# Transformer with a gated and an expert feed-forward on one core: the stage behind the attention reordered, its bias moved

## The chip, the cores and the metric

One core of a Trainium2 chip runs the whole program. The engines are TensorE (PE; its weight loads are shown as PEld), VectorE (DVE), ScalarE (ACT) and GpSimd (POOL); SyncE (SP) only issues DMAs. The metric is the device time of one execution in microseconds (us), lower is better.

## What is computed

The input x is 2 x 2048 tokens of width 512. Four layers follow one another: a gated low-rank steering of x, a rotation of its columns, a transformer layer, and an expert feed-forward with a layer norm. The part that matters here is the transformer layer between its attention and its feed-forward:

```python
x = _ln(src) * (1.0 + scale) + shift
... # scores, bias, mask, softmax, ctx = probs @ v
x = x + (ctx @ Wo + bo)
h = _ln(x) * g2 + beta2
ff = _gelu2(h @ W1 + b1) @ W2 + b2
```

All of it is float32. Products are made as three matmuls of parts rounded to a shorter float (high times high, low times high, high times low), added up in PSUM.

## The kernel before, in words

The program is five passes with a barrier between them: `constants` (the small matrices, the mean of x, and the mask turned to bf16), `prepare` (layer norm, q, k, v, and the embedding x2 stored to DRAM), `attend` (the attention, about 2460 of the 4347 us), `mix` (the stage that is changed) and `feeds` (both feed-forwards).

In `mix` the 4096 tokens go in NG = 8 groups of GT = 4 tiles of 128 tokens. Each engine runs its own instruction stream in written order, and semaphores join them. For each group:

- SP loads the context (`ctx_in`, 128 x 4 x 512, one buffer) and four tiles of x2.
- `high` (ACT, L1341) rounds the context to `ctx_t0`, and `low` (DVE, L1372) takes the rest to `ctx_t1`, one instruction for each of C = 4 blocks of 128 columns of D over all 512 tokens.
- `product` (PE, L1320) makes 12 matmuls of 512 columns for each token tile into one of four banks `mix_op`.
- POOL adds the bias bo to each tile of x2 (L1286). Between these it loads and splits the weights of the first feed-forward (`Weights`, L1174, L1185, L1187).
- `normalise` (DVE) adds the product and x2 to x3 (L1383), takes statistics (L1385, L1387), and, once ACT has the square root (`deviations`, L1352), scales to `xn` (L1391, L1392). The four tiles follow one another.
- `turn_h` (PE, L1307) transposes xn, 16 transposes into two banks `mix_hp` in turn; `affine` (ACT, L1347) applies g2 and beta2 to each of the four blocks; SP stores them.

PE's order is: products of group g, then the turns of group g, then the products of group g+1. DVE's order is: four `low` of group g, then its four tiles. ACT's is: four `high` of group g, four `affine` of group g-1, four square roots of group g. Groups 1 to 7 are one loop body on the engines (SP's loop leaves out the last). PE waits for all five constant loads (Wo in two parts, bo, g2, beta2) before its first product.

Of the kernel before, what the change touches and what calls it, by code (L numbers as in the profile page):

```python
# [36 lines left out]
P = 128  # L37
# [82 lines left out]
def constants(k, i, keep, scr):  # L120
# [4 lines left out]
    with ExitStack() as ctx:  # L125
# [32 lines left out]
        ada_t = sb("ada_t", [2 * C, B * P])  # L158
        vtv, u_t, m_t = (sb(n, [R, R]) for n in ("vtv", "u_t", "m_t"))
# [45 lines left out]
        loads = [  # L205
            (b_ada_t[:], i.b_ada.rearrange("(f p) -> p f", p=P)),
# [12 lines left out]
        with nc.Block() as block:  # L219
# [35 lines left out]
            def _(pool):  # L255
# [13 lines left out]
                pool.wait_ge(shifts_set, 6)  # L269
                nc.gpsimd.affine_select(out=keep.eye[:], in_=keep.eye[:], compare_op=ALU.not_equal, fill=1.0,  # L270
# [17 lines left out]
            def _(dve):  # L288
# [8 lines left out]
                def multiply_angles():  # L297
                    dve.wait_ge(angles_loaded, 16 * len(angle_loads))
                    dve.wait_ge(shifts_set, 6)
                    link(nc.vector.tensor_copy(step_f[:], step_i[:]))  # L300
                    link(nc.vector.tensor_scalar(step_f[:], step_f[:], 40.0, None, ALU.mult))
# [44 lines left out]
                def add_ada():  # L346
                    dve.wait_ge(ada_ps_ready, 1)
                    link(nc.vector.tensor_tensor(keep.ada[:], ada_ps[:], b_ada_t[:].unsqueeze(2).to_broadcast([P, 2 * C, B]), ALU.add))
                    nc.vector.tensor_scalar(keep.ada[:, 0:C], keep.ada[:, 0:C], 1.0, None, ALU.add).then_inc(ada_ready, 1)
# [117 lines left out]
            def _(pe):  # L467
# [17 lines left out]
                for step in range(R):  # L485
# [9 lines left out]
                    if step == 30:  # L495
                        pe.wait_ge(ada_ready, 1)
                        for b in range(B):
                            nc.tensor.transpose(row_ps[1][0:2 * C, b * P:(b + 1) * P], keep.ada[:, :, b], keep.eye[:]).then_inc(ada_turned, 1)
# [709 lines left out]
def mix(k, i, keep, scr):  # L1208

    nc = k.nc  # L1210
    with ExitStack() as ctx:
        sb = lambda *a: k.sb(ctx, *a)
        wo = [sb(f"wo{w}", [P, C, D], F32R) for w in range(2)]
        bo, g2, beta2 = sb("bo", [P, D]), sb("g2", [P, C]), sb("beta2", [P, C])
        ctx_in = sb("ctx_in", [P, C, GTOK])
# [6 lines left out]
        hp = [k.ps(ctx, f"mix_hp{n}", [P, 512]) for n in range(2)]  # L1222
        op = [k.ps(ctx, f"mix_op{n}", [P, D]) for n in range(GT)]
        consts_loaded, ctx_loaded = k.sem("mx_consts_loaded"), k.sem("mx_ctx_loaded")
        x2_loaded = [k.sem(f"mx_x2_loaded{t}") for t in range(GT)]
        ct_high, ct_low, wo_ready, x2_ready, x3_ready = (
            k.sem("mx_" + n) for n in ("ct_high", "ct_low", "wo_ready", "x2_ready", "x3_ready"))
        own, var_ready, std_ready, xn_ready, xn_turned, h_ready, idle = (
            k.sem("mx_" + n) for n in ("dve_chain", "var_ready", "std_ready", "xn_ready", "xn_turned", "h_ready", "idle"))
        x3_stored, h_stored = k.sem("mx_x3_stored"), [k.sem(f"mx_h_stored{c}") for c in range(C)]  # L1230
        row = lambda ap: ap.rearrange("(a n) -> a n", a=1)
        loads = [(wo[w][:].bitcast(F32), scr.wo[w].rearrange("(c p) n -> p c n", p=P)) for w in range(2)]
        loads += [(bo[:], row(i.bo).to_broadcast([P, D]))]
        loads += [(t[:], v.rearrange("(c p) -> p c", p=P)) for t, v in ((g2, i.g2), (beta2, i.beta2))]
        grouped = lambda ap: ap.rearrange("(g t p) d -> g p t d", t=GT, p=P)
        tile_of = lambda ap, g: grouped(ap)[ds(g, 1)].rearrange("a p t d -> p (a t) d")

        def load_ctx(sp, g):
            sp.dma_start(ctx_in[:], scr.ctx_t.rearrange("(c p) n -> p c n", p=P)[:, :, ds(g * GTOK, GTOK)]).then_inc(ctx_loaded, 16)

        def load_x2(sp, g, t):
            sp.dma_start(x2[t][:], scr.x2[ds(g * GTOK + t * P, P), :]).then_inc(x2_loaded[t], 16)

        def store_x3(sp, g):
            sp.wait_ge(x3_ready, g * GT + GT)
            sp.dma_start(tile_of(scr.x3, g), x3[:]).then_inc(x3_stored, 16)

        def store_h(sp, g):
            for c in range(C):
                sp.wait_ge(h_ready, g * C + c + 3)  # L1250
                sp.dma_start(scr.ht[c * P:(c + 1) * P, ds(g * GTOK, GTOK)], ht[c][:]).then_inc(h_stored[c], 16)

        with nc.Block() as block:
            @block.sync
            def _(sp):
                load_ctx(sp, 0)
                for t in range(GT):
                    load_x2(sp, 0, t)
                for dst, src in loads:
                    sp.dma_start(dst, src, allow_slow_non_contiguous=True).then_inc(consts_loaded, 16)  # L1260

                def after(sp, g, more):
                    if more:
                        sp.wait_ge(ct_low, g * C + C + 2)
                        load_ctx(sp, g + 1)
                        for t in range(GT):
                            sp.wait_ge(x3_ready, g * GT + t + 1)
                            load_x2(sp, g + 1, t)
                    store_x3(sp, g)
                after(sp, 0, True)  # L1270
                with sp.Fori(1, NG - 1) as g:
                    store_h(sp, g - 1)
                    after(sp, g, True)
                store_h(sp, NG - 2)
                after(sp, NG - 1, False)
                store_h(sp, NG - 1)
                sp.wait_ge(x3_stored, 16 * NG + 16)
                for c in range(C):
                    sp.wait_ge(h_stored[c], 16 * NG + 16)

            @block.gpsimd
            def _(pool):
                def residual(g):
                    for t in range(GT):
                        pool.wait_ge(x2_loaded[t], g * 16 + 16)
# [571 lines left out]
```

## Time and profile before

| | us |
|---|---|
| median of 3 runs (4337.37 to 4341.9) | 4339.49 |
| the profiled execution, its own time | 4348.42 |
| its span | 4346.7 |
| `mix`: from the first load (2643.2) to the end of the last affine (2836.0) | 192.8 |
| of it: first product (2658.1) to that end | 177.9 |

The profiled execution is 8.9 us longer than the median of the runs, and 1.7 us longer than its span. Times in the rows below count from the start of the span. Over the whole span PE is busy 95%, DVE 67%, ACT 50% and POOL 59%. In the slices of the profile that hold `mix`, PE is at seven to eight tenths.

### The profile page before, as it was taken

Reading aid. Unit: us, or ns where it says so; the run is one execution under the profiler, and the core shown is the slowest. Engines: PE = TensorE matmul, PEld = TensorE weight load, DVE = VectorE, ACT = ScalarE, POOL = GpSimd, SP = SyncE. Lnnn points to the kernel's source line nnn. Section 1 sums busy time; section 2 is a strip of 40 time slices with the busy share of each in tenths; the row PEclk is TensorE's granted clock in tenths of the full one; section 3 lists DMA queues with packets and bytes.
Section 4 is the critical chain, followed back from the end, with each engine's and each line's share of the span. In section 5 each row is a group of like instructions: output and inputs, shape, how many; then the busy total and the mean of one; then the engine's idle time right before and its main releaser. Section 6 shows DMA issues by size and latency. Waiting matters only on the chain. (4 is left out here: it accounts for less than half of the span.)

```text
span 4346.7 us, 100831 instructions
## 1 busy us (share of the span) xinstructions
PE 4134.2 (95%) x36439; PEld 3308.3 (76%) x36439; DVE 2917.2 (67%) x5861; ACT 2167.9 (50%) x3119; POOL 2546.6 (59%) x1027
## 2 busy tenths in 40 slices
PE   7799979999999999999999997789999999999997
PEld 3477758888888888888888885567777778787876
DVE  6465559999999999999999995634444443344333
ACT  5322248888888888888888883211111111111111
POOL 1422159999999999999999995700000053146312
PEclk9999979999999999999999998889999999999999
DMA  8444389999999999999999985620100021012100
GB/s 290 167 174 145 145 299 343 327 342 341 341 342 337 339 332 343 337 326 336 347 341 325 338 321 167 226 59 33 54 29 29 30 84 57 30 54 88 56 29 30
DMA packets 316356, 905.82 MB, mean 208 GB/s; under 512 B 39488, under 2 KB 137808, under 8 KB 246560
## 3 DMA queue, kind: packets, MB, share of 16 engines
q1 hardware_dynamic: 305120, 867.71, 58.4%
q0 software_dynamic: 11072, 36.01, 2.7%
q8 instruction: 92, 1.51, 0.1%
q14 instruction: 72, 0.59, 0.0%
HBM read 792.44 MB, written 111.16 MB: 208 GB/s over the span
## 5 line engine op out<-in xcount | busy, mean ns | idle before, releaser
L935 POOL TENSOR_TENSOR unit<-unit,mask 128x1920 f32<-128x1920 f32 x512 | 1961.6, 3892 | 140.6 <-DMA unit<-in_bias 81.4
L1091 DVE CUSTOM_DVE_ANT_0 unit<-score_ps,unit 128x1024 f32<-128x1024 f32 x1024 | 1246.7, 1217 | 132.5 <-PE score_ps L956 86.5
L1032 ACT ACTIVATE unit<-unit,neg_max 128x2048 f32<-128x2048 f32 x512 | 1027.7, 2007 | 19.3 <-DVE neg_max L1106 19.3
L971 PE MATMUL turn_ps<-eye,unit 128*128 128x128 f32 x8192 | 996.3, 275 | 0.9 <-ACT unit L1032 0.6
L971 PEld LDWEIGHTS turn_ps<-eye,unit 128*128 128x128 f32 x8192 | 910.9, 141 | 104.1 <-DVE probs_t L1113 29.3
L1039 ACT COPY probs_t<-turn_ps 128x512 f32<-128x512 f32 x1280 | 719.0, 584 | 341.7 <-PE turn_ps L971 341.7
L1588 PE MATMUL ff_fp<-ff_ht,w 128*128 128x512 f32 x3072 | 768.6, 399 | 28.4 <-DVE ff_ht L1695 13.3
L1600 PE MATMUL ff_acc<-w,ff_hid 128*128 128x512 f32 x3072 | 758.4, 396 | 1.2 <-DVE ff_hid L1706 1.2
L1588 PEld LDWEIGHTS ff_fp<-ff_ht,w 128*128 128x128 f32 x3072 | 576.7, 189 | 173.7 <-issue 20.8
L1600 PEld LDWEIGHTS ff_acc<-w,ff_hid 128*128 128x128 f32 x3072 | 577.2, 188 | 141.7 <-issue 1.6
L956 PE MATMUL score_ps<-k_stack,q_stack 128*128 128x512 f32 x2048 | 619.9, 424 | 34.9 <-DVE part_max L1091 19.1
L990 PE MATMUL out_ps<-probs_t,v_tile 128*32 128x128 f32 x16384 | 553.1, 276 | 1.1 <-DMA v_tile<-v_dram 0.6
L1113 DVE COPY probs_t<-turn_ps 128x512 f32<-128x512 f32 x768 | 525.0, 684 | 1.8 <-PE turn_ps L971 1.8
L1704 DVE CAST ff_hid<-ff_sig 128x512 fp32r<-128x512 f32 x256 | 164.6, 643 | 500.7 <-PE ff_acc L1600 500.2
L956 PEld LDWEIGHTS score_ps<-k_stack,q_stack 128*128 128x128 f32 x2048 | 341.5, 189 | 193.5 <-issue 117.9
L990 PEld LDWEIGHTS out_ps<-probs_t,v_tile 128*32 128x32 f32 x16384 | 416.3, 109 | 87.0 <-issue 86.0
L1519 POOL TENSOR_TENSOR ff_res<-ff_res,ff_gate_out 128x2048 f32<-128x2048 f32 x8 | 37.4, 4675 | 644.8 <-DMA ff_res<-x_dram 614.6
L1641 ACT ACTIVATE ff_sig<-ff_fp,ff_gate_b 128x512 f32<-128x512 f32 x128 | 88.0, 688 | 587.9 <-PE ff_fp L1588 581.9
L1638 ACT ACTIVATE ff_sig<-ff_fp,ff_expert_in 128x512 f32<-128x512 f32 x128 | 88.2, 689 | 436.7 <-PE ff_fp L1588 436.6
L1526 POOL TENSOR_TENSOR ff_res<-ff_res,ff_gamma 128x512 f32<-128x512 f32 x32 | 43.2, 1350 | 353.9 <-DVE ff_res L1730 353.9
L1701 DVE SCALAR_TENSOR_TENSOR ff_sig<-ff_fp,ff_gate_in,ff_sig 128x512 f32<-128x512 f32 x128 | 95.9, 749 | 222.5 <-ACT ff_sig L1641 222.5
L1706 DVE TENSOR_TENSOR ff_hid<-ff_sig,ff_hid 128x512 fp32r<-128x512 f32 x256 | 210.5, 822 | 8.8
(214 smaller groups left out, 3298.9 us busy)
## 6 DMA issues: line engine op xcount, KB each, us to landing
unit<-in_bias SPq DMA_DIRECT2D x512, 1024.0 KB, 9.7
mask<-mask_dram SPq DMA_DIRECT2D x128, 512.0 KB, 7.8
q_stack<-q_dram SPq DMA_DIRECT2D x512, 64.0 KB, 5.4
k_stack<-k_dram SPq DMA_DIRECT2D x128, 256.0 KB, 8.0
mask_dram<-mask_bf SPq DMA_DIRECT2D x32, 512.0 KB, 3.7
q_dram<-qk_parts SPq DMA_DIRECT2D x32, 512.0 KB, 3.1
k_dram<-qk_parts SPq DMA_DIRECT2D x32, 512.0 KB, 2.8
ff_res<-x_dram SPq DMA_DIRECT2D x16, 1024.0 KB, 5.5
```

What stands on the lines that cost most here:

```text
L935: nc.gpsimd.tensor_tensor(unit[u][:, 0:POOLED], unit[u][:, 0:POOLED], mask[r % 2][:, 0:POOLED], ALU.add).then_inc(unit_masked, 1)
L956: last = mm(at, qst[t][:, h, :], kst[par][h][:, cols], start=True, stop=True)
L971: last = nc.tensor.transpose(at[:, kk * P:(kk + 1) * P], src[:, keys], keep.eye[:])
L990: last = mm(out_ps[h * DH:(h + 1) * DH, 0:P], vt[:, kt, h * DH:(h + 1) * DH], probs_t[t][:, h, kt, :], start=(kt == 0), stop=(kt == KT - 1))
L1032: nc.scalar.activation(unit[u][:], unit[u][:], ACT.Exp, bias=neg_max[:, u:u + 1], accum_out=total[:, t, h:h + 1]).then_inc(exp_done, 1)
L1039: nc.scalar.copy(probs_t[t][:, h, j * GRP:(j + 1) * GRP, :].rearrange("p k q -> p (k q)"), turn_ps[idx % T_BANKS][:]).then_inc(turn_free[i ...
L1091: nc.vector.tensor_tensor_reduce(out=unit[u][:, cols], in0=score_ps[half][:], in1=unit[u][:, cols], scale=1.0, scalar=LOWEST, op0=ALU.add, ...
L1113: nc.vector.tensor_copy(probs_t[t][:, h, j * GRP:(j + 1) * GRP, :].rearrange("p k q -> p (k q)"), turn_ps[idx % T_BANKS][:]).then_inc(turn ...
L1588: last = mm(fp[fc % 2][:], keep.w1[w][:, c, fc * P:(fc + 1) * P], ht[n][a][:, c, :], start=(m == 1), stop=(m == 3 * C))
L1600: last = mm(acc[t][:], hid[fc % 2][a][:, tok], keep.w2[w][:, fc, :], start=(fc == 0 and m == 0), stop=(fc == FC - 1 and m == 2))
L1704: nc.vector.tensor_copy(hid[fc % 2][0][:], sig[fc % 2][:]).then_inc(hid_high, 1)
L1706: nc.vector.tensor_tensor(hid[fc % 2][1][:], sig[fc % 2][:], hid[fc % 2][0][:].bitcast(F32), ALU.subtract).then_inc(hid_low, 1)
```

## The change

In `mix`, every group is written out, and the orders change. `high` and `low` now take one token tile with all four blocks (128 x 4 x 128) instead of one block with all tokens. The context comes in two halves of two tiles, each a buffer of its own, and is asked for one iteration earlier. PE's order is now: products 0 and 1 of group g, turns of group g-1, products 2 and 3 of group g; each product waits only for its own tile's `low`. The turned tiles have four banks `mix_hp`, one for each block. DVE makes the `low` of group g+1 between the tiles of group g, and ACT likewise its `high`. x3 is stored tile by tile. PE waits for the two parts of Wo only; g2 and beta2 have a semaphore that ACT waits for.

The bias bo is no longer loaded or added in `mix`: `constants` loads it as a column layout (`bo_pad`) and adds it to the shift row (`ada_bo`), so that the stored x2 holds it already. That is one more small DMA and memset on POOL and one more DVE instruction there, and 32 POOL additions fewer in `mix`; the DVE waits for the load of x2 itself.

The core of the diff:

```diff
+            (bo_pad[:, C:2 * C], i.bo.rearrange("(f p) -> p f", p=P)),
...
+                    nc.vector.tensor_tensor(ada_bo[:], keep.ada[:], bo_pad[:].unsqueeze(2).to_broadcast([P, 2 * C, B]), ALU.add).then_inc(ada_ready, 1)
...
-        ctx_in = sb("ctx_in", [P, C, GTOK])
+        ctx_in = [sb(f"ctx_in{half}", [P, C, 2 * P]) for half in range(2)]
-        hp = [k.ps(ctx, f"mix_hp{n}", [P, 512]) for n in range(2)]
+        hp = [k.ps(ctx, f"mix_hp{n}", [P, 512]) for n in range(C)]
...
+                load_ctx(0, 0)
+                for w in range(2):
+                    sp.dma_start(wo[w][:].bitcast(F32), scr.wo[w].rearrange("(c p) n -> p c n", p=P)).then_inc(wo_loaded, 16)
+                load_x2(0, 0)
+                load_ctx(0, 1)
...
-                    residual(2 * q)
                     weights.quarter(0, q)
-                    residual(2 * q + 1)
                     weights.quarter(1, q)
...
-                pe.wait_ge(consts_loaded, 16 * len(loads))
-                product(0)
-                with pe.Fori(1, NG) as g:
-                    turn_h(g - 1)
-                    product(g)
+                pe.wait_ge(wo_loaded, 32)
+                for g in range(NG):
+                    product(g, 0)
+                    product(g, 1)
+                    if g:
+                        turn_h(g - 1)
+                    product(g, 2)
+                    product(g, 3)
...
+                for g in range(NG):
+                    deviation(g, 0)
+                    if g + 1 < NG:
+                        high(g + 1, 0)
+                    if g:
+                        affine(g - 1, (0, 1))
+                    deviation(g, 1)
+                    if g:
+                        affine(g - 1, (2, 3))
+                    if g + 1 < NG:
+                        high(g + 1, 1)
...
+                for g in range(NG):
+                    more = g + 1 < NG
+                    residual(g, 0)
+                    if more:
+                        low(g + 1, 0)
+                    residual(g, 1)
+                    normalise(g, 0)
+                    normalise(g, 1)
+                    if more:
+                        low(g + 1, 1)
+                    residual(g, 2)
+                    normalise(g, 2)
+                    residual(g, 3)
+                    if more:
+                        low(g + 1, 2)
+                    normalise(g, 3)
+                    if more:
+                        low(g + 1, 3)
```

How the streams stand: first DVE of the kernel before, from the last `low` of a group in the loop body (`ctx_t1`) to the second tile's addition to x3.

```order
L1372 TENSOR_TENSOR ctx_t1<-ctx_in,ctx_t0 128x512
L1376 ISA
L1383 TENSOR_TENSOR x3_mix<-mix_op0,x2_in0 128x512
L1385 BN_STATS stats2<-x3_mix 128x6
L77 ISA
L1387 BN_AGGR mv2<-stats2 128x2
L1383 TENSOR_TENSOR x3_mix<-mix_op1,x2_in1 128x512
```

And DVE of the changed kernel, in the body of group 1 from its first tile on; `ctx_in0` and `ctx_in1` are the halves of the next group's context.

```order
L1386 TENSOR_TENSOR x3_mix<-mix_op0,x2_in0 128x512
L1388 BN_STATS stats2<-x3_mix 128x6
L1390 BN_AGGR mv2<-stats2 128x2
L1379 TENSOR_TENSOR ctx_t1<-ctx_in0,ctx_t0 128x4x128
L1386 TENSOR_TENSOR x3_mix<-mix_op1,x2_in1 128x512
L1388 BN_STATS stats2<-x3_mix 128x6
L1390 BN_AGGR mv2<-stats2 128x2
L1396 RECIPROCAL rstd2<-std2 128x1
L1397 TENSOR_SCALAR xn2<-x3_mix,mv2,rstd2 128x512
L1396 RECIPROCAL rstd2<-std2 128x1
L1397 TENSOR_SCALAR xn2<-x3_mix,mv2,rstd2 128x512
L1379 TENSOR_TENSOR ctx_t1<-ctx_in0,ctx_t0 128x4x128
```

The subtraction of one tile of the next group has moved behind the first tile's statistics, and another behind the second tile's scaling.

On ACT, in the body of group 1 of the changed kernel (`std2` is the square root, the copies to `ctx_t0` are `high`, `h_out` is `affine`):

```order
L1350 ACTIVATE std2<-mv2,eps5 128x1
L1340 CAST ctx_t0<-ctx_in0 128x4x128
L1346 ACTIVATE h_out0<-mix_hp0,beta2,g2 128x512
L1346 ACTIVATE h_out1<-mix_hp1,beta2,g2 128x512
L1350 ACTIVATE std2<-mv2,eps5 128x1
L1346 ACTIVATE h_out2<-mix_hp2,beta2,g2 128x512
L1346 ACTIVATE h_out3<-mix_hp3,beta2,g2 128x512
L1340 CAST ctx_t0<-ctx_in0 128x4x128
L1350 ACTIVATE std2<-mv2,eps5 128x1 x2
L1340 CAST ctx_t0<-ctx_in1 128x4x128 x2
```

Each `high` now stands behind a square root of the group at work, and the second one also behind two `affine`. Before, four `high`, four `affine` and four square roots stood in three blocks.

## Rows read from the trace of the kernel before

**Rows 1.** Busy time by stretch: PE, PEld, DVE, ACT, POOL; then PEclk, DMA share, GB/s.

```profile
2640.00:2658.00 18.00, 0.10 (x4) 0.00 (x0) 2.79 (x5) 2.18 (x4) 0.56 (x1) 0.57 0.80 271
...
2702.00:2724.00 22.00, 16.07 (x64) 12.49 (x64) 14.53 (x25) 6.25 (x12) 16.36 (x17) 0.85 0.71 238
```

**Rows 2.** Waits from 2640 to 2840: waiter, releaser, total us, times, longest.

```profile
DVE x_mix L1383 <- PE mix_op L1320: 56.6, 23, 11.7
...
PE mix_hp L1307 <- DVE xn L1392: 32.4, 8, 5.4
```

**Rows 3.** Timeline of one group: start, us, engine, instruction, idle before.

```profile
2719.18 1.09 PE L1307 MATMUL mix_hp<-eye,xn 128*128 128x128 f32 x8 [3.22 <-DVE xn L1392]
...
2724.12 13.11 PE L1320 MATMUL mix_op<-wo,ctx_t 128*128 128x512 f32 x48 [1.07 <-DVE ctx_t L1372]
...
2729.04 0.69 DVE L1383 TENSOR_TENSOR x_mix<-mix_op,x_in 128x512 f32<-128x512 f32 x1 [4.97 <-PE mix_op L1320]
```

**Rows 4.** Timeline of one tile of the last group, POOL idle from 2826.8.

```profile
2825.32 0.69 DVE L1383 TENSOR_TENSOR x_mix<-mix_op,x_in 128x512 f32<-128x512 f32 x1 [0.41 <-PE mix_op L1320]
...
2826.05 0.69 DVE L1385 BATCH_NORM_STATS2 stats<-x_mix 128x6 f32<-128x512 f32 x1
2826.90 0.18 DVE L1387 BATCH_NORM_AGGREGATE mv<-stats 128x2 f32<-128x6 f32 x1 [0.16 <-DVE stats L1385]
2827.00 0.13 DVE L1391 RECIPROCAL rstd<-std 128x1 f32<-128x1 f32 x1
2827.12 0.29 ACT L1352 ACTIVATE std<-mv,eps 128x1 f32<-128x1 f32 x1 [2.51 <-DVE mv L1387]
2827.17 0.55 DVE L1392 TENSOR_SCALAR xn<-x_mix,mv,rstd 128x512 f32<-128x512 f32 x1
```

**Rows 5.** Groups of instructions from 2638 to 2840: busy us, mean ns, idle before.

```profile
L1286 POOL TENSOR_TENSOR x_in<-x_in,bo 128x512 f32<-128x512 f32 x32 | 46.8, 1488 | 13.9 <-DMA beta<-in_beta 13.9
L1187 POOL TENSOR_TENSOR w<-w_raw,w 128x512 fp32r<-128x512 f32 x32 | 42.3, 1321 | 2.7
L1372 DVE TENSOR_TENSOR ctx_t<-ctx_in,ctx_t 128x512 fp32r<-128x512 f32 x32 | 38.6, 1265 | 8.7 <-ACT ctx_t L1341 8.7
L1392 DVE TENSOR_SCALAR xn<-x_mix,mv,rstd 128x512 f32<-128x512 f32 x32 | 28.6, 895 | 1.2
...
L1347 ACT ACTIVATE h_out<-mix_hp,beta,g 128x512 f32<-128x512 f32 x32 | 24.3, 775 | 11.2 <-PE mix_hp L1307 10.7
...
L1185 POOL CAST w<-w_raw 128x512 fp32r<-128x512 f32 x32 | 21.4, 670 | 33.6 <-DMA w_raw<-in_W 33.6
...
L1341 ACT CAST ctx_t<-ctx_in 128x512 fp32r<-128x512 f32 x32 | 17.4, 615 | 12.9 <-DMA ctx_in<-ctx_dram 12.3
```

**Rows 6.** Timeline of the stage's start.

```profile
2646.14 1.03 SPq L1260 DMA_DIRECT2D wo<-wo_parts  x2
...
2649.24 2.50 DVE L1372 TENSOR_TENSOR ctx_t<-ctx_in,ctx_t 128x512 fp32r<-128x512 f32 x4 [8.74 <-ACT ctx_t L1341]
...
2658.10 13.63 PE L1320 MATMUL mix_op<-wo,ctx_t 128*128 128x512 f32 x48 [18.00 <-DMA beta<-in_beta]
...
2663.43 0.69 DVE L1383 TENSOR_TENSOR x_mix<-mix_op,x_in 128x512 f32<-128x512 f32 x1 [11.69 <-PE mix_op L1320]
...
2665.26 1.28 ACT L1352 ACT_TABLE_LOAD   x1 [14.49 <-DVE mv L1387]
```

**Rows 7.** Timeline of POOL, one half-quarter of weights, first and last instruction.

```profile
2684.27 1.09 POOL L1174 DMA_DIRECT2D w_raw<-in_W  x2
...
2697.41 1.59 POOL L1187 TENSOR_TENSOR w<-w_raw,w 128x512 fp32r<-128x512 f32 x1
```

**Rows 8.** Timeline of PE's last instructions in the stage.

```profile
2831.22 3.95 PE L1307 MATMUL mix_hp<-eye,xn 128*128 128x128 f32 x16 [3.14 <-DVE xn L1392]
```

**Rows 9.** Busy time by stretch inside a group, as in Rows 1.

```profile
2685.00:2689.00 4.00, 4.00 (x19) 3.23 (x18) 2.73 (x7) 0.33 (x2) 0.98 (x3) 1.00 0.80 266
```

**Rows 10.** DMA of the first 130 us.

```profile
DMA packets 16341, 37.75 MB, mean 290 GB/s; under 512 B 3105, under 2 KB 3121, under 8 KB 16335
```

More of the change, by code:

```diff
@@ L1231, in mix @@
[L1231 to L1251, printed above, removed]
+        x3_stored, h_stored = [k.sem(f"mx_x3_stored{t}") for t in range(GT)], [k.sem(f"mx_h_stored{c}") for c in range(C)]
@@ L1255, in _ @@
             def _(sp):
-                load_ctx(sp, 0)
-                for t in range(GT):
[L1258 to L1279, printed above, removed]
+                def load_ctx(g, half):
+                    want(sp, ct_low, (g - 1) * GT + 2 * half + 2)
+                    at = g * GTOK + half * 2 * P
+                    sp.dma_start(ctx_in[half][:], scr.ctx_t.rearrange("(c p) n -> p c n", p=P)[:, :, at:at + 2 * P]).then_inc(ctx_loaded[half], 16)
@@ L1349, in deviations @@
-                def deviations(g):
-                    for t in range(GT):
-                        act.wait_ge(var_ready, g * GT + t + 1)
-                        nc.scalar.activation(std[:, t:t + 1], mv[:, t, 1:2], ACT.Sqrt, bias=keep.eps5[:]).then_inc(std_ready, 1)
-                high(0)
-                act.wait_ge(consts_loaded, 16 * len(loads))
-                deviations(0)
-                with act.Fori(1, NG) as g:
-                    high(g)
-                    affine(g - 1)
-                    deviations(g)
@@ L1361, in _, with high, affine @@
-                affine(NG - 1)
+                def high(g, t):
+                    want(act, wo_ready, (g - 1) * GT + t + 1)
+                    act.wait_ge(ctx_loaded[t // 2], g * 16 + 16)
+                    nc.scalar.copy(ct[0][:, :, tok(t)], ctx_in[t // 2][:, :, tok(t % 2)]).then_inc(ct_high, 1)
+                def affine(g, pieces):
+                    for c in pieces:
+                        act.wait_ge(xn_turned, g * C + c + 1)
+                        want(act, h_stored[c], g * 16)
+                        nc.scalar.activation(ht[c][:], hp[c][:], ACT.Identity, scale=g2[:, c:c + 1], bias=beta2[:, c:c + 1]).then_inc(h_ready, 1)
@@ L1363, in _ @@
+                affine(NG - 1, range(C))
             @block.vector
             def _(dve):
[L1365 to L1392 removed]
```

162 lines of the change are left out of this document (91 added, 71 removed).

## The prediction

> **What bounds the kernel now.** I read the page first, which puts TensorE at 95% over the whole span, so that time can only come out of stretches where it stands still. `mix` is one: in a typical 22 us of it PE is busy 16.1 us, at a granted clock of 0.85, and DVE 14.5, POOL 16.4 and ACT 6.3 [rows 1]. No engine is full there, so the stage is a chain. The list of waits names its links: PE waited 32.4 us in 8 times for xn from DVE, and DVE waited 56.6 us in all for products from PE [rows 2]. The timeline shows the link in one group: PE stands 3.22 us before the turns, 1.07 us before the products, and then DVE stands 4.97 us until the first product is there [rows 3]. PE and DVE take turns. The seven starts of a first product from 2658.10 on are 21.1 to 24.7 us apart, 22.3 in the mean; the one shown is at 2724.12 [rows 3]. Before that, PE stands 18.00 us for the last of the small loads [rows 6].
>
> **The pace of a group after.** With the turns inside the next products and each `low` between two tiles, PE has work of the next group while DVE finishes this one. What a group costs each engine:
>
> - PE: the products of a group took 13.11 us [rows 3], at a clock that is partly low. At full clock 19 matmuls began in 4.00 us [rows 9], so a tile's 12 take 2.5 to 2.8 and all 48 some 10 to 11; 8 turns took 1.09 [rows 3], so PE needs 13 us when the clock stays up. If turns (3.95, [rows 8]) and one product (5.1, see the start) run at the low level, it needs 3.95 + 5.1 + 3 x 2.8 = 17.5.
> - ACT: four `high` of 0.615, four `affine` of 0.775, four roots of 0.29 [rows 4, 5], 6.7 us.
> - DVE: from the addition of a tile (2825.32) to the reciprocal (2827.00) are 1.68 us, from there to the end of the scaling (2827.17 + 0.55) 0.72 us [rows 4]; a `low` beside an idle POOL took 0.63 to 0.69 us (four in 2.50, [rows 6]). Four tiles: 4 x (1.68 + 0.72 + 0.69) = 12.4 us.
>
> DVE's own work is then not the largest, but in the new order it waits for ACT four times in a group, for things that ACT can only do once DVE has made the variance. The root starts 0.22 us after the aggregate and takes 0.29 (2826.90, 2827.12), where DVE was free again 0.10 after it [rows 4]. So a scaling straight behind its own statistics (tile 2) waits 0.41; the first and third `low`, with a `high` of 0.61 behind the root [rows 5] and 0.05 of handing over, wait 1.07 each; the second `low` stands behind a root, two `affine` (1.55) and a `high`: it is ready 2.72 us after the aggregate, of which DVE fills 1.54 with two scalings, and waits 1.18. Sum 3.7: 16.1 us for a group. That is above PE's 13; PE's 17.5 needs a long stand before it, which a group of 16.1 does not leave twice running. So DVE with its waits sets the pace.
>
> **POOL beside DVE.** The scaling takes 0.55 us alone but 0.895 in the mean, the `low` 0.69 alone but 1.265 [rows 4, 5, 6]: 4 x (0.345 + 0.575) = 3.7 us for a group, while POOL works on the same memory. Of POOL's work 46.8 us were the additions of bo, which stood beside the `low`, and 63.7 us the weights [rows 5]. The additions are gone. The weights stay, and now run from the start without a break: a half-quarter went from 2684.27 to 2699.00, 14.7 us, with 4 x (0.67 + 1.32) = 8.0 us of POOL at work [rows 7, 5]. Eight of them take about 119 us, from 2644 to 2763, with POOL at work 0.54 of that. The `low` and scaling beside it are not in the trace in this mix. Bounds: nothing, and the 3.7 of before. I take 0.37 for a `low` and 0.30 for a scaling, nearer to the row of before: 2.7 us for a group as long as the weights last. Longer scalings fill 0.6 of the second `low`'s wait. So a group costs 12.4 + 2.7 + 3.1 = 18.2 us beside the weights and 16.1 after them.
>
> The Trainium skill (SBUF — State Buffer, section "Who interferes with whom") states that VectorE and GpSimd share a port pair as an exclusive lock, held for the whole instruction. By this rule a DVE instruction finds POOL inside one with a chance of 0.54 and waits for what is left of it, about half of 1 us: 8 x 0.27 = 2.2 us for a group, and the sum would gain 3 us more.
>
> **The start.** Wo was issued at 2646.14 behind 2 MB of other loads, and the products began at 2658.10 on the last small load [rows 6]. Now Wo follows half a context (0.5 MB) and is issued about 1.5 us earlier; POOL's first weights (0.5 MB) run beside it. The 3.1 MB up to Wo's end at about 0.3 MB/us (271 GB/s in the mean of this stretch with its lead-in, [rows 1]) and 1 to 2 us of lead land at 2654.5. Bounds 2651 and 2658.1. g2 and beta2 still come last, about when ACT makes its first root; the table load of 1.28 us [rows 6] now delays the first `low` of group 1.
>
> **The sum.** First product 2654.5; first tile at the low clock to DVE 5.3 (2658.10 to 2663.43, [rows 6]); table load 1.3; seven bodies with a `low`, six beside the weights, 6 x 18.2 = 109.2, and one of 16.1. The last body has no `low`, but turns and products that began cold in it: 3.95 + 5.1 less 1 us of lead put its third tile at 8.0, then 1.68 + 0.41 + 0.72 twice, 13.6. Turns and last `affine` 3.95 + 0.78 = 4.7. The end is at 2804.7. Before it was 2831.22 + 3.95 + 0.78 = 2836.0 [rows 8, 5]. That is 31.3 us less. What follows (the stores, the barrier, the first loads of `feeds`) has the same order and moves with it.
>
> **What else moves.** In SP's queue each iteration now has the stores of h behind the second tile, then a half context that waits for the second `low`; it is issued more than 10 us before its `high`, a landing takes about 6, and x2 has a full iteration. I cost them at nothing; if that cover went, a late half would cost the 5 us of its landing in each group. The cover of the turns is thin: when PE has stood for xn, turns (3.95) and third product (5.1) at the low clock end 8.0 us after DVE's first tile, which asks for it at 8.4. In `constants`, the added DVE instruction of 0.17 us lies in a wait for ACT. The added load is 512 pieces of 4 bytes in a stretch that DMA fills: 16341 packets in 130 us on 16 engines are 0.13 us each at most, so 512 more cost 0 to 4 us [rows 10]; small ones should cost less than the mean, and I take 1. POOL's memset (0.1 us) is hidden.
>
> Against the profiled execution's own 4348.4: -31.3 + 1 = 4318.1. The median of the runs lies 8.9 lower: **4309**.
>
> **Rivals.**
> - *POOL hurts DVE as much as before or more* (0.14). For: the weights now run beside DVE without a gap. Against: the 32 additions are gone. At 3.7 a group costs 19.1: 6 x 0.9 = 5 us less gain, 4315. With every `low` and scaling fully covered (about 6 us a group) a group costs 21.3: 4328.
> - *DMA sets the pace* (0.10). A group moves 4.2 MB in context, x2, x3 and h, and the weights 0.07 MB/us. At 18.2 us this is 301 GB/s; 238 went with a share of 0.71 [rows 1], so 0.9. Should no more than 271 pass, as in the best stretch shown, and with the context in pieces of 1 KB instead of 2, a group takes 4.2 / (0.271 - 0.07) = 20.9 us: 6 x 2.7 = 16 less, 4325. For: nothing waits for DMA in the middle now, but at a slower pace.
> - *DVE is hardly hindered* (0.08): all groups at 16.1: 6 x 2.1 = 13 more gain, 4296 to 4299.
> - *PE's clock stays low, and it is slower* (0.02). PE still stands before the turns, up to 18.2 - 13 = 5 us a group. If the clock then did not come back between two such waits, a tile of products would cost 5.2 and a group 4 x 5.2 + 3.95 = 24.8 us: 8 x 24.8 from 2654.5 end at 2853.7, 4358. It decides from a group of 22.7 on, with a tile of 4.7 in the mean. Against: within the group shown the clock is at 1.00, the upper of its two levels, a few us after products began [rows 9]. The Trainium skill (TensorE: Matmul & The Clock Gate, section "The HAM clock gate") says that the throttled rate is the default and that activity releases it. By it each wait may begin a slow piece, but the work behind it ends it.
> - *The order does not overlap* (0.04), because a wait in one of the queues brings back the old turn-taking: only the start's 3.6 us are gained, 4337.
>
> **How the numbers follow.** My forecast has 0.62. A measurement of this kernel tells 0.2% (8.7 us) from no change. All cases but the last two lie below 4330.8: faster 0.94; the last one is within it, 0.04; slower 0.02. The range reaches from the unhindered DVE with its start (4298) to most of the DMA case and of the heavier POOL: 4298 to 4322.
>
> **What the profile after would show.** The first products of the groups 18 us apart, 16 for the last one or two; PE's remaining wait before the turns or second half; DVE's waits for ACT's `high` of 0.5 to 1.2 us, three a group; POOL's weights done near 2763, and `low` near 1.05 us in the mean before that and 0.69 after; first product near 2654.5; `attend` as long as before. Wrong would be: groups above 20 us, waits for `ctx_in` or x2, or a clock of 0.50 through whole groups.

## The result and the profile after

The changed kernel takes 4290.41 us (median of four runs, 4288.45 to 4305.39) against 4340.69 us of the kernel before on the same chip: ratio 0.9889, 95% interval 0.9872 to 0.9907. The forecast was 4309, its range 4298 to 4322: the direction was right and the time lies below the range. The profiled execution took 4305.39 us, the longest of the four.

For every trace I cut the span at three events: the first and the last write of a context tile in `attend`, and the first product of `feeds`. The column `attend` is the stretch between the first two. The whole attention, from its first matmul at 573.4 to 2640.5, is about 2067 of the 4347 us in the kernel before, not the 2460 given above. "To the affine" is the time from the last context tile to the end of the last `affine`; a group's body runs from the add of its first tile to that of the next group, the mean over seven. All in us.

| trace | attend | mix | to the affine | mean body | feeds |
|---|---|---|---|---|---|
| before | 2007.6 | 208.3 | 195.8 | 22.3 | 1498.2 |
| before, second trace | 2010.0 | 198.4 | 182.1 | 20.5 | 1497.4 |
| after | 2023.2 | 161.6 | 149.5 | 16.2 | 1486.5 |
| after, second trace | 2011.6 | 168.1 | 155.8 | 17.0 | 1486.7 |

The stretch up to the first context tile took 632.6 and 633.2 before, 632.4 and 631.1 after: the work added to `constants` cost nothing that shows. The longer `attend` belongs to that one execution, as the second trace of the same kernel has 2011.6; over all traces of this study `attend` took 2003.6 to 2023.2. In the mean of two traces each, `mix` lost 38.5 us and `feeds` 11.2, together 49.7 of the median's 50.3. That `feeds` would change, my prediction did not say.

Busy time of after, in three stretches (start, body, last group), columns as in [rows 1]:

```profile
2655.60:2676.20 20.60, 5.52 (x13) 4.36 (x14) 2.88 (x5) 2.28 (x4) 7.30 (x11) 0.59 0.84 279
2676.20:2789.90 113.70, 99.61 (x448) 80.89 (x448) 87.55 (x168) 40.00 (x81) 64.48 (x77) 0.94 0.91 302
2789.90:2805.10 15.20, 10.81 (x55) 8.98 (x52) 8.91 (x21) 6.97 (x12) 9.15 (x10) 0.81 0.66 236
```

In the bodies PE is now busy 88% of the time at a granted clock of 0.94, where [rows 1] had 73% at 0.85. The waits of the stage, as in [rows 2]:

```profile
POOL w L1190 <- DMA w_raw<-in_W: 55.4, 23, 6.6
DVE ctx_t L1379 <- ACT ctx_t L1340: 33.7, 21, 9.1
...
PE mix_hp L1322 <- DVE xn L1397: 17.6, 8, 3.6
...
PE mix_op L1314 <- DMA wo<-wo_parts: 15.2, 1, 15.2
...
DVE x_mix L1386 <- PE mix_op L1314: 1.6, 1, 1.6
```

DVE's 56.6 us of waits for products are 1.6; in their place stands 33.7 for ACT's high parts, 16.1 of it at the start. The second trace of the kernel before splits what stood there in two, 33.2 us for products and this:

```profile
DVE x_mix L1383 <- POOL x_in L1286: 23.8, 4, 7.3
```

So POOL's additions were a second chain beside the turn-taking of PE and DVE. In the two traces of before POOL's last weight was done 186.5 and 185.6 us from the last context tile, the last `affine` after 195.8 and 182.1: the two chains were about equally long. Groups of instructions, against [rows 5]:

```profile
L1192 POOL TENSOR_TENSOR w<-w_raw,w 128x512 fp32r<-128x512 f32 x32 | 42.3, 1323 | 2.7
L1379 DVE TENSOR_TENSOR ctx_t<-ctx_in,ctx_t 128x512 fp32r<-128x512 f32 x32 | 27.3, 858 | 33.7 <-ACT ctx_t L1340 33.7
...
L1397 DVE TENSOR_SCALAR xn<-x_mix,mv,rstd 128x512 f32<-128x512 f32 x32 | 21.9, 683 | 1.2
...
L1190 POOL CAST w<-w_raw 128x512 fp32r<-128x512 f32 x32 | 20.3, 634 | 55.4 <-DMA w_raw<-in_W 55.4
```

The `low` fell from 1265 to 858 ns, the scaling from 895 to 683. The start and the turns at the end, against [rows 6, 8]:

```profile
2658.60 0.39 SPq L1250 DMA_DIRECT2D ctx_in<-ctx_dram  x1
...
2670.68 10.54 PE L1314 MATMUL mix_op<-wo,ctx_t 128*128 128x512 f32 x33 [15.20 <-DMA wo<-wo_parts]
...
2676.21 0.69 DVE L1386 TENSOR_TENSOR x_mix<-mix_op,x_in 128x512 f32<-128x512 f32 x1 [1.62 <-PE mix_op L1314]
```

```profile
2800.59 3.67 PE L1322 MATMUL mix_hp<-eye,xn 128*128 128x128 f32 x16 [3.56 <-DVE xn L1397]
...
2801.57 1.27 POOL L1192 TENSOR_TENSOR w<-w_raw,w 128x512 fp32r<-128x512 f32 x1
2801.74 3.34 ACT L1346 ACTIVATE h_out<-mix_hp,beta,g 128x512 f32<-128x512 f32 x4 [1.99 <-PE mix_hp L1322]
```

POOL's last weight is done at 2802.84, 2.2 us ahead of the last `affine` at 2805.08. The prediction had it 42 us ahead.

### The profile page after: what moved, and what is told of

The parts are those of the page before. It is cut to its first block and busy times, and to the rows that moved or that the text cites. A ratio compares the mean times of both kernels' runs of the same rounds, so it can differ in the third digit from the quotient of the medians.

```text
span 4303.7 us, 100470 instructions
## 1 busy us (share of the span) xinstructions
PE 4114.9 (96%) x36439; PEld 3298.8 (77%) x36439; DVE 2893.3 (67%) x5862; ACT 2166.5 (50%) x3119; POOL 2503.5 (58%) x997
```

## The experiments

Ratios are to the kernel before on the same chip, with 95% intervals; kernels without one ran once, with a profile, and are read by their stages.

**One part at a time: the bias alone.** The kernel before with the `constants` part of the change, and without POOL's additions:

```diff
-                    residual(2 * q)
                     weights.quarter(0, q)
-                    residual(2 * q + 1)
                     weights.quarter(1, q)
...
-                            dve.wait_ge(x2_ready, g * GT + t + 1)
+                            dve.wait_ge(x2_loaded[t], g * 16 + 16)
```

> The order, the banks and the context loads of before; only the bias moves into the stored embedding, and GpSimd's 32 additions of this stage go (its weights no longer wait for the constants). Theory A (VectorE sets the pace, GpSimd disturbs it a little, the new order brings most): VectorE's subtraction falls from 1265 ns to about 900 and its scaling from 895 to about 700, 4 of each per group, of which only a part lies on the path since VectorE still waits for TensorE: 1 to 1.5 us per group, 8 to 12 us less in the stage of 208.3 us, ratio 0.9975. Theory B (GpSimd's additions were the main brake): at least 25 of the 46.7 us that the whole change took out of the stage, ratio below 0.994. Both: the ratio of the whole change was 0.9889.

Ratio 0.9975 (0.9957 to 0.9993), 10.8 us by it. `mix` took 185.9, mean body 18.8, `low` 685 ns, scaling 630. The ratio is that of theory A, and excludes B's by its interval; the `low` fell further than A had it (about 900). By the traces `mix` lost 12.5 to 22.4 us, since the kernel before itself varies that much.

**The order alone.** The changed kernel, with POOL's additions kept:

```diff
+                    residual(2 * q)
                     weights.quarter(0, q)
+                    residual(2 * q + 1)
                     weights.quarter(1, q)
```

> The new order, four banks and the halved context, but the 32 additions of the bias stay on GpSimd, before the weights of each half-quarter as in the kernel before. Theory A: 30 to 38 us of the 46.7 us remain, the stage takes 170 to 178 us, ratio about 0.992; VectorE's adds of the residual wait for GpSimd now and then, since the additions stand in one queue with the weights and come up to a half-quarter late. Theory B: under 22 us remain, ratio above 0.995. A third outcome, that the additions now stand on the path themselves (a group's four additions come behind 8 weight pieces): the stage is longer than 190 us.

Ratio 0.998 (0.9961 to 0.9998). `mix` took 200.8, mean body 21.4: the third outcome. By the trace `feeds` alone (1486.1) is 11 to 12 us shorter than before, more than the 0.2% of the ratio. The waits and POOL's groups:

```profile
DVE x_mix L1390 <- POOL x_in L1297: 32.2, 7, 5.8
```

```profile
L1187 POOL TENSOR_TENSOR w<-w_raw,w 128x512 fp32r<-128x512 f32 x32 | 43.1, 1347 | 2.7
L1297 POOL TENSOR_TENSOR x_in<-x_in,bo 128x512 f32<-128x512 f32 x32 | 41.2, 1316 | 11.9 <-DMA bo<-in_bo 11.0 <-DMA x_in<-x_dram 0.9
L1185 POOL CAST w<-w_raw 128x512 fp32r<-128x512 f32 x32 | 20.9, 653 | 43.0 <-DMA w_raw<-in_W 43.0
```

The additions of a group stand in POOL's queue behind four pieces of weights, each of which waits for its load, and DVE waits at each of seven groups for the first of them. POOL paces the stage, and its last weight, 188.2 us from the last context tile, comes after the last `affine` at 184.5. So the two parts are not a sum: the order is worth nothing in `mix` until the additions leave POOL, and then the two bring 38.5 where the bias alone brings 10.8 by its ratio, or 12.5 to 22.4 by the traces.

**TensorE's turns first.**

```diff
-                    product(g, 0)
-                    product(g, 1)
                     if g:
                         turn_h(g - 1)
+                    product(g, 0)
+                    product(g, 1)
```

> The changed kernel, but TensorE turns the scaled tiles of a group ahead of the next group's first product instead of behind its second. Theory A: VectorE's next add then waits for 16 turns (2 to 4 us) and a product (2.9 us) after the last scaling, of which about 1.9 us are covered by its subtraction: 3.1 to 5.1 us more in each of 7 bodies, mean body 19.4 to 21.4 us instead of 16.2, and VectorE waits 22 to 36 us for products (1.6 after the change). Rival K (the place of the turns matters little; what helped were the early subtractions and adds on VectorE): under 1 us per body.

Mean body 22.0, `mix` 202.8, 4336.68 us. Theory A, a little dearer than worked out. DVE's waits are shown without their releaser, in seven places of up to 6.8 us, 43.4 in all where theory A had 22 to 36; one ends at 2709.23, 3.1 us after the first product of the group began (2706.09), about as long as a product takes. PE waits 50.5 us for xn, against 32.4 in the kernel before:

```profile
PE mix_hp L1322 <- DVE xn L1397: 50.5, 8, 7.8
...
DVE x_mix L1386 <- issue: 43.4, 7, 6.8
```

The place of the turns is worth 5.0 to 5.8 us a body against the two traces of the changed kernel; without it nothing of the gain in `mix` is left.

**Two banks.**

```diff
-        hp = [k.ps(ctx, f"mix_hp{n}", [P, 512]) for n in range(C)]
+        hp = [k.ps(ctx, f"mix_hp{n}", [P, 512]) for n in range(2)]
```

> The changed kernel with two banks for the turned tiles instead of four, as before: the turns of the third and fourth pieces wait until ScalarE has done the affines of the first two, which stand in its queue behind a deviation and a high copy. Theory A: TensorE waits for this 2 to 3 us per group while VectorE has its own work; little of it reaches the adds of tiles 2 and 3, 0.3 to 1 us per body, mean body 16.5 to 17.2. Rival L (the banks are worth as much as the place of the turns): 2 us or more per body.

Mean body 17.0 and `mix` 170.2, 4302.05 us. `mix_hp` has half the banks, and PE waits 16.5 us in 7 waits for an `affine` to empty one. The two traces of the changed kernel have 16.2 and 17.0, so this lies within theory A, but no price of having two banks is shown.

**One whole context buffer.**

```diff
-                    want(sp, ct_low, (g - 1) * GT + 2 * half + 2)
+                    want(sp, ct_low, g * GT)
```

> The changed kernel with one context buffer of a whole group, loaded after the last subtraction that reads it, instead of two halves. Theory A: the load of 1 MB takes 5.3 to 5.9 us to land from its issue after the last subtraction of a group, and ScalarE wants it some 2.4 us after that, so ScalarE's high copy of the next group's first tile waits about 3 us and VectorE's subtraction with it, in 6 of 7 bodies: mean body 16.2 to about 18.8 us, 18 us in the stage. Rival M (VectorE finds other work beside the wait, or the load is no later than the half was): under 0.8 us per body.

Mean body 20.6, 4324.92 us: the mechanism of theory A, at 3.6 to 4.3 us a body instead of 2.6. ACT waits where it should:

```profile
ACT ctx_t L1335 <- DMA ctx_in<-ctx_dram: 41.5, 7, 12.2
```

`mix` took 193.2, so most of what the change gained there (203.3 before, 164.8 after, means of two traces) is gone without the halves.

**No weights beside the stage.**

```diff
-                for q in range(QUARTERS):
-                    weights.quarter(0, q)
-                    weights.quarter(1, q)
                 pool.wait_ge(keep.expert_loaded, 16)
```

> The changed kernel with all of GpSimd's gate weights moved to the start of the last stage; there TensorE waits for them, so that the total gets much longer and only the bodies of the middle stage count. Theory A: nothing disturbs VectorE then, its subtractions take 690 ns and its scalings 550 ns, and each body takes 15.0 us (as the one undisturbed-looking body of the changed kernel, 2693.16 to 2708.18), the stage's last affine at 140 us from the last context tile. The prediction's term for it was 16.1 us. Rival J (the bodies are late for other things than GpSimd): above 15.6 us.

The weights are made in `feeds` instead, which waits for them (1510.7 us; 4314.39 in all). The first body took 15.35, the six others 15.01 to 15.02, `low` 690 ns and scaling 546, last `affine` 138.7 us from the last context tile. One body on DVE; the other rows are alike:

```profile
2675.42 0.69 DVE L1383 TENSOR_TENSOR x_mix<-mix_op,x_in 128x512 f32<-128x512 f32 x1
2676.14 0.69 DVE L1385 BATCH_NORM_STATS2 stats<-x_mix 128x6 f32<-128x512 f32 x1
2676.98 0.18 DVE L1387 BATCH_NORM_AGGREGATE mv<-stats 128x2 f32<-128x6 f32 x1
2678.04 0.69 DVE L1376 TENSOR_TENSOR ctx_t<-ctx_in,ctx_t 128x512 fp32r<-128x512 f32 x1 [0.88 <-ACT ctx_t L1337]
2678.65 0.68 DVE L1383 TENSOR_TENSOR x_mix<-mix_op,x_in 128x512 f32<-128x512 f32 x1
...
2682.59 0.69 DVE L1376 TENSOR_TENSOR ctx_t<-ctx_in,ctx_t 128x512 fp32r<-128x512 f32 x1 [0.89 <-ACT ctx_t L1337]
...
2685.30 0.16 DVE L1393 RECIPROCAL rstd<-std 128x1 f32<-128x1 f32 x1 [0.36 <-ACT std L1347]
...
2688.58 0.69 DVE L1376 TENSOR_TENSOR ctx_t<-ctx_in,ctx_t 128x512 fp32r<-128x512 f32 x1 [0.87 <-ACT ctx_t L1337]
...
2690.44 0.68 DVE L1383 TENSOR_TENSOR x_mix<-mix_op,x_in 128x512 f32<-128x512 f32 x1
```

From 2675.42 to 2690.44 are 15.02 us, with four waits of 0.88 + 0.89 + 0.36 + 0.87 = 3.0. A `low` of 0.69 lets the next add start 0.61 after it.

**Less and more of POOL's work.** The changed kernel without POOL's subtraction in this stage, so that the low parts of these weights are missing from its result, and the changed kernel with each subtraction twice:

```diff
+        if not self.n:
+            self.pool.sem_inc(self.keep.w_ready[second], 1)
+            return
         self.nc.gpsimd.tensor_tensor(low, ...
```

```diff
+        if not self.n:
+            self.nc.gpsimd.tensor_tensor(low, ...
+            self.pool.wait_ge(self.again, (q * 2 + second) * PARTS + part + 1)
         self.nc.gpsimd.tensor_tensor(low, ...
```

> The changed kernel, but GpSimd leaves out the subtraction (the low part) of the gate's weights in this stage: the low parts are set to zero once at its start, so the low parts of those weights are missing from the result; loads and casts stay. GpSimd's busy time beside VectorE falls by 42 us of 63. Theory A (GpSimd disturbs VectorE a little): the subtraction of VectorE falls from 858 to about 740 ns, the scaling from 683 to 600, 4 of each per group, so 0.8 us per body, the mean body from 16.2 to 15.4 us. Rival J (bodies over 15.0 us are late for loads of context and x, or for DMA): the mean body stays above 16.

> The changed kernel, but GpSimd does each subtraction of the gate's weights in this stage twice: 42 us more of GpSimd's busy time. Theory A: 0.6 to 0.9 us more per body (the mean body 16.2 to about 17.0), and the weights end at about 180 us instead of 147 from the last context tile, so that GpSimd alone ends the stage. By the prediction's own price (2.7 us per body for 8 subtractions and casts less) it would be 1.8 us more per body, mean 18.0. Rival J: the body does not move.

Mean bodies 15.7 and 17.0, `low` 805 and 954 ns, scaling 565 and 909, 4287.16 and 4326.44 us. With no weights, casts alone, once and twice, the body is 15.1, 15.7, 16.2 and 17.0. The bodies lengthen with POOL's work, as theory A has it, and the 18.0 that the prediction's price made of the last was not reached. Alone, though, none of these is a clean price:

**The changed kernel again.**

> The changed kernel, unchanged, for a second trace. If the 15.6 us longer attention of its first profiled execution belongs to that execution, this one takes about 4288 us and its attention 2003 to 2015 us. Last stage 1486 to 1487 us (the place of its code is the same). Mean body: Theory A, in which VectorE's own work and GpSimd's disturbance set it, 16.0 to 16.5 us as before; if bodies vary as those of the kernel before did (22.3 and 20.6 us in its two traces), it can lie a microsecond off.

4299.16 us, mean body 17.0, as with twice the subtraction. Its rows:

```profile
L1379 DVE TENSOR_TENSOR ctx_t<-ctx_in,ctx_t 128x512 fp32r<-128x512 f32 x32 | 31.3, 983 | 32.1 <-ACT ctx_t L1340 32.0
...
L1397 DVE TENSOR_SCALAR xn<-x_mix,mv,rstd 128x512 f32<-128x512 f32 x32 | 25.5, 797 | 1.2
```

The steps from casts to once to twice are no larger than the difference of these two executions, 1.2 and 2.0 us a body above 15.0, and are not shown one by one; that the body without POOL is 15.0, is. That it is POOL that lengthens DVE's instructions shows within each trace. Two `low` of one body of after:

```profile
2690.88 0.69 DVE L1379 TENSOR_TENSOR ctx_t<-ctx_in,ctx_t 128x512 fp32r<-128x512 f32 x1 [0.87 <-ACT ctx_t L1340]
...
2692.14 1.10 DVE L1379 TENSOR_TENSOR ctx_t<-ctx_in,ctx_t 128x512 fp32r<-128x512 f32 x1
```

POOL made nothing during the first; it made a cast from 2692.03 to 2692.69 and a subtraction from 2692.77 on beside the second. Counted over the whole stage of after, 16 `low` met no cast, subtraction or addition of POOL and took 693 ns at most, and 16 met one and took 1027 in the mean; in after's second trace it is 14 of 694 at most against 18 of 1212 in the mean. In all sixteen traces of this study no `low` without POOL beside it took over 694 ns, and those with POOL took up to 1794. With the bias moved alone, one of 32 met POOL, which is why the `low` fell to 685 there although the weights ran on. So the loss of a body depends on how POOL's instructions fall beside DVE's.

**Where the 11 us of `feeds` come from: the kernel before again, and with TensorE's loop written out.**

> The kernel before, unchanged, for a second trace of it. In the first one the last stage took 11.7 us longer than in the changed kernel, 8.8 us of it in three stretches in which TensorE waited for nothing that the profile shows (at 3771.6, 3774.7 and 3961.3), and the attention 15.6 us less. If these belong to the kernel, they are here again at the same places; if they vary from one execution to the next, the last stage is 1486 to 1490 us, as after the change.

`feeds` took 1497.4, with stands of 3.96 and 4.30 us at the same two places: they belong to the kernel. PE in before, and at the same place of after:

```profile
3764.36 2.96 PE L1600 MATMUL ff_acc<-w,ff_hid 128*128 128x512 f32 x12
3771.64 2.86 PE L1588 MATMUL ff_fp<-ff_ht,w 128*128 128x512 f32 x7 [4.31 <-issue]
```

```profile
3732.84 2.96 PE L1619 MATMUL ff_acc<-w,ff_hid 128*128 128x512 f32 x12
3736.51 3.07 PE L1607 MATMUL ff_fp<-ff_ht,w 128*128 128x512 f32 x12 [0.70 <-PE ff_acc L1619]
```

Both have a gap here, 4.31 and 0.70 us, and behind the long one seven products take 2.86 us, where twelve took 2.96 ahead of it; the granted clock from 3760 to 3780 is 0.91. Two such places make the 10 to 11 us between the kernels, 5 to 6 us each.

```diff
-                with pe.Fori(1, NG) as g:
+                for g in range(1, NG):
                     turn_h(g - 1)
                     product(g)
```

> The kernel before, with one edit: TensorE's loop over groups 1 to 7 of this stage is written out instead of being a hardware loop; the order of its work, and every other engine, stay. It asks where 11.5 us of the last stage come from: that stage took 1497 to 1498 us in both traces of the kernel before and with the bias alone moved, and 1486 us in the three kernels with the new order, whose loops of this stage are all written out; its own code is the same in all. In the first three TensorE stands still for 4 us at two places with no releaser, and packets of the instruction queue are under way just there (3 between 3760 and 3780 of before), and none at the same place after the change. Theory F (where TensorE's own code lies in instruction memory decides whether the loops of the last stage fetch again): the last stage moves away from 1497 us, likeliest to 1486, ratio 0.9974, and the middle stage stays at 198 to 208 us. Rival G (it hangs on another engine's code, or on where the stage's stores and loads leave the queues): it stays at 1497 us, ratio 1.000.

Ratio 0.9991 (0.9975 to 1.0007); `feeds` took 1501.7. It moved by 4, but not to 1486: the stands stayed and the small one behind grew from 0.17 to 1.08. That leaves both theories alive, so I moved TensorE's code alone in the changed kernel:

```diff
                 turn_h(NG - 1)
+                for _ in range(64):
+                    pe.sem_inc(idle_pe, 1)
```

> The changed kernel with 64 instructions more on TensorE at the end of this stage (each adds one to a semaphore that nobody reads), so that its code of the last stage lies 64 instructions further on. With the loop written out the kernel before kept the two stalls of 4 us at the starts of groups of the last stage (at 923 and 1115 us from its start) and its small gap moved from after 7 products to after 5; the three kernels with the new order have none. Theory F (the place of TensorE's own code decides, and pe_written_out lay only a few instructions off the changed kernel's place, on the other side of an edge): the last stage moves from 1486.5 to between 1490 and 1502 us, or stays if no edge is crossed. Rival G (another engine's code decides): it stays at 1486 to 1487 us. So only a move decides; none leaves it open. The other stages do not change by more than 4 us, the time of the 64 instructions.

`feeds` took 1496.8, 10.3 us more, for 64 instructions that ran before it. The stands are back, at two earlier groups (196 and 381 us into `feeds`), and the gap at the old place is short:

```profile
3000.36 2.96 PE L1622 MATMUL ff_acc<-w,ff_hid 128*128 128x512 f32 x12
3007.17 1.79 PE L1610 MATMUL ff_fp<-ff_ht,w 128*128 128x512 f32 x6 [3.85 <-issue]
...
3741.17 1.20 PE L1610 MATMUL ff_fp<-ff_ht,w 128*128 128x512 f32 x4 [0.71 <-PE ff_acc L1622]
```

DMA packets of one instruction queue over the span (packets, MB, share), in before, after and this kernel:

```profile
q8 instruction: 92, 1.51, 0.1%
```

```profile
q8 instruction: 77, 1.26, 0.1%
```

```profile
q8 instruction: 95, 1.56, 0.1%
```

Kernels with the stands fetch 15 to 18 packets more. It is so in all sixteen traces: five have two stands of 3.9 to 4.4 us each and 92 or 95 packets, the eleven others have none and 77. Theory F is shown for TensorE: its last stage has hardware loops, and where its code lies decides whether, and at which rounds, the engine stands for code. The Trainium skill (Runtime: NRT & Kernel Launch, section "Instruction fetch mechanics") says that a taken branch to code outside the window that is held forces a fetch before execution goes on; the trace agrees, with 92 packets against 77. Which places are good was not worked out.

**Two tiles ahead, and then a quarter later.** The changed kernel with another order on DVE, and ACT's queue to match:

```diff
                     residual(g, 0)
-                    if more:
-                        low(g + 1, 0)
                     residual(g, 1)
                     normalise(g, 0)
+                    if more:
+                        low(g + 1, 0)
                     normalise(g, 1)
```

> The changed kernel with another order on VectorE and ScalarE: two residual adds with their statistics, then scaling and subtraction of tile 0, of tile 1, then the same for tiles 2 and 3, and ScalarE does deviation and high copy for two tiles in a row. Each handoff to ScalarE has then other VectorE work beside it. Theory A (VectorE's own work plus its waits for ScalarE set the pace of a group): a group's body unhindered takes 12.4 us of instructions and 2.6 us of such waits; 1.5 to 2 us of the waits go in each of 7 bodies, 10 to 14 us less, ratio to before 0.986. Theory B (TensorE is next: 48 products 11.44 us and 16 turns 1.97 us, with what they wait for, 13.4 to 15 us per group): the body falls by under 0.7 us, under 5 us less, and TensorE's waits for the scaled tiles shrink to nothing while VectorE waits for products. Theory C (DMA or GpSimd set the pace of the bodies beside the weights): no change.

Ratio 0.9893 (0.9856 to 0.9929), 4294.05 us: no faster than the change. But the mean body was 14.1, DVE waited for no high part after the start, and the last `affine` was done 134 us from the last context tile, 15 to 22 us earlier. It went into a new wait. ACT's last `affine` ends at 2770.96, and POOL goes on:

```profile
2767.62 3.34 ACT L1346 ACTIVATE h_out<-mix_hp,beta,g 128x512 f32<-128x512 f32 x4 [3.06 <-PE mix_hp L1322]
...
2775.25 0.61 POOL L1190 CAST w<-w_raw 128x512 fp32r<-128x512 f32 x1 [1.86 <-DMA w_raw<-in_W]
...
2783.84 1.26 POOL L1192 TENSOR_TENSOR w<-w_raw,w 128x512 fp32r<-128x512 f32 x1
```

Theory A had the body right, B falls with it, and C had the total right for another reason: POOL doesn't pace the bodies, it ends the stage, with its last weight 148.2 us from the last context tile. So the last kernel takes a quarter of the weights out of the stage:

```diff
-                for q in range(QUARTERS):
+                for q in range(QUARTERS - 1):
...
+                last = gate_weights(nc, pool, i, keep)
+                last.quarter(0, QUARTERS - 1)
+                last.quarter(1, QUARTERS - 1)
                 pool.wait_ge(vec_loaded, 16 * N_VEC)
```

> Two tiles ahead, and GpSimd prepares only three of the four quarters of the gate's weights in this stage and the fourth at the start of the last stage, which needs it some 45 us in. Two tiles ahead had its last affine at 134 us from the last context tile (149.5 after the change), but GpSimd's weights went on to 148, and the stage ends with the later of both. Theory H (GpSimd's chain of 32 loads, 4.5 us each with waits of 55 us for the loads, is the next bound): the first product of the last stage comes 14 us earlier, at 147 us instead of 161 from the last context tile, ratio to before 0.986. Rival I (the end is set by the loads and the barrier between the stages, or TensorE then waits for the fourth quarter): under 4 us or none, ratio 0.989.

Ratio 0.9836 (0.9806 to 0.9865), 4281.96 us beside 4351.65 of before: the lowest ratio of the study. Its interval ends below that of the change and just overlaps that of two tiles ahead. `mix` took 151.6, 9.5 us less than two tiles ahead; `feeds` 1489.6, 3.7 us more, with one wait of PE for DVE of 4.20 us while POOL works on the late quarter. Theory H, at two thirds of its size. Together that is 5.9 us, where the two ratios lie 25 us apart; the two kernels ran on different chips, and where the rest lies these stages do not show.

## Why the prediction was wrong

Two terms of its sum failed. The one that put the time below the range is what follows the stage: it was priced at nothing, because it "has the same order and moves with it", and `feeds` became 11.2 us shorter. Inside the stage it is the pace of a group, 16.1 us unhindered, where 15.0 was measured.

By its own steps, where 164.5 us to the affine (2804.7 - 2640.2) were forecast and the two traces have 149.5 and 155.8:

- **What bounds the group**: right for after, where DVE with its waits for ACT sets the pace; half of it for before. PE and DVE took turns, but POOL's additions and weights were a chain as long (last weight at 186.5 and 185.6 us), and with the order alone it held the stage at 200.8. The prediction counted the additions only as work that slows DVE.
- **The pace of a group, 16.1 us unhindered**: too high. Measured 15.0. The four waits are 3.0, not 3.7, and DVE's work 12.0, not 12.4: I added busy times, where the next instruction starts 0.08 us before the end of a `low` or a scaling. With a table load of 1.3 that cost the first body only 0.3, the bodies without POOL take 105.4 instead of 7 x 16.1 + 1.3 = 114.0: 8.6 us.
- **POOL beside DVE, 2.1 us a body net**: 1.2 and 2.0 measured. Against 12.6 us for six bodies stand 8.3 and 13.8 over seven. The weights took 143 us instead of 119: without the additions POOL waits more for its loads, 55.4 us instead of 33.6, so it disturbs more thinly and longer. By the longer `low` and scaling alone (against 690 and 546 ns) it is 4 x (0.168 + 0.137) = 1.2 us and 4 x (0.293 + 0.251) = 2.2, where I had 2.7. The estimate of 2.2 us that I worked out by the rule of the Trainium skill (SBUF — State Buffer, "Who interferes with whom") is the upper one of these, and the traces agree with its kind too: the longest `low` of all took 1794 ns, 1.1 us above 690, where one POOL subtraction takes 1.3.
- **The start**: first add 20.6 us from the last context tile, forecast 19.6. 1 us too early.
- **The last body**: 10.6 and 11.8 instead of 13.6. I let turns and products begin at the low clock; in the first trace 24 products took 5.84 us and 15 turns 1.80.
- **The end**: 4.5 instead of 4.7. **The constants**: 0 instead of 1.

The sum of the stage's misses is -8.6 - 4.3 + 1.0 - 2.9 - 0.2 = -15.0 in the first trace, and -8.6 + 1.2 + 0.9 - 1.8 - 0.4 = -8.7 in the second. That they did not show in full in the total is luck: the trace of before from which I subtracted was 6.9 us longer to the affine than the mean of its two. Against those means `mix` lost 38.5 us where 31.3 were forecast, 7.2 more.

- **What follows the stage**: 11.2 us less in `feeds` instead of nothing, by where TensorE's code lies. Without them the median would be 4301.6, inside the range; the low body alone would not have put it outside. The sum for the median is then 38.5 + 11.2 = 49.7 us, against the 30.3 that I forecast.

The rivals: *DVE is hardly hindered* comes nearest in time, but for its size only, since POOL does disturb. *POOL hurts DVE as much or more* falls, with 1.2 and 2.0 us a body. *DMA sets the pace* falls: share 0.91 at 302 GB/s, and nothing waits for context or x2 in a body. *PE's clock stays low* falls with a granted clock of 0.94 in the bodies. *The order does not overlap* fell for the change, but it is near to what the order alone did, through POOL's queue.

## What to carry to other kernels

When the order is changed so that two engines overlap, price a body from start to start, with its handoffs, and not by sums of busy time; then ask what runs beside the stage and ends with it, as the next gain goes there. Where two chains are about equally long, shortening one brings little, and the parts of a change are not a sum: here the order was worth nothing while POOL's additions stood in a queue behind loads. A change that adds or removes instructions ahead of hardware loops can move a later stage by a quarter of a per cent, so compare stages that were not touched before a gain is given to those that were.

## What the runs showed that was not expected

- Stands of 3.9 to 4.4 us of TensorE at group starts of `feeds`, with packets of the instruction queue beside them; the changed kernel has none, and with 64 idle instructions ahead it has two, at 196 and 381 us into the stage, where the kernel before has them at 923 and 1113.
- The same code had bodies of 22.3 and 20.5 us before, 16.2 and 17.0 after, in two executions each, by how POOL's instructions fall beside DVE's: the `low` took 1265 and 966 ns before, 858 and 983 after. DVE's statistics took 695 ns in every trace of the study.
